# Sharing a kernel's row loads and stores between two DMA queues, and new places for ScalarE's and the last pair's steps

## The chip, the core and the metric

The kernel runs on one core of a Trainium2 chip. TensorE (PE) multiplies; VectorE (DVE), ScalarE (ACT) and GpSimd (POOL) do the elementwise work; SyncE (SP) only issues DMAs. ScalarE issues DMAs too, from its own instruction stream, so that an issue stands in line with its arithmetic. Each of the two has its own DMA queue. The metric is device time in microseconds (us), the median of the runs shown. A profile of one more execution goes with it: engine rows, DMA rows and the clock granted to TensorE.

## What is computed

`x` is 8192 x 128 and `adj` 8192 x 8192, both f32. `adj` is 268 MB and is read once. The reference, cut to what matters:

```python
h = h_add(h_mul(x, embed), embed_bias)                     # [8192, 128], row numbers: tanh, arctanh, norms
neigh = exp_map_zero(adj @ log_map_zero(h))                # the large product
out = h_mul(concatenate((x, neigh), axis=1), layer)        # projection, again with row numbers
out = h_add(out, layer_bias)
x = layernorm(x + out)                                     # residual, mean and variance of each row, no weights
```

## The kernel before

**Tiling.** `adj` is taken in 16 blocks of 512 rows, two blocks a *pair* (`m`, 8 pairs). A block is summed over 8192 columns in 16 *units* of 4 tiles, so a pair has 32 units (`n` from 0 to 31; `u` counts them through the kernel). Two units make a *step*, 512 rows by 1024 columns in four quadrants of 32 partitions, and 6 slots `a_in` hold steps. SyncE loads quadrants 0 and 1 of a step and ScalarE quadrants 2 and 3 (`load_adj`, L263), each once the slot's former units are multiplied (`unit_multiplied`).

**Per unit.** VectorE turns the unit in place (L328). From the second pair on, two of a unit's four tiles are split into two parts: ScalarE rounds them into `a_high` (L599), GpSimd takes the rest, `a_low` (L784), and TensorE multiplies the other two tiles plainly (L843) and the split ones with three products (L855 to L857). At its turn `n`, ScalarE rounds unit `n + 3` (`HIGH_AHEAD`); there are 4 buffers `a_high`.

**Per pair.** Each block's sums leave PSUM through ScalarE (`lift_block`, L670 and L671) and are projected by TensorE (L901, L902): the first block of pair `m` after unit 17 of the pair, the second after unit 1 of the next. Then a *chain* of small steps goes over 8 tiles of 128 rows: VectorE `sums`, ScalarE `v_tanh` (L695), VectorE `y` (from L486), ScalarE `squares` (L700), VectorE `log_argument`, ScalarE `log` (L645), VectorE `m_norm`, ScalarE `tanh` (L649), VectorE `coefs` (from L383), GpSimd `rest`, VectorE `residual` (L517), `variance`, `shift` (to L541), ScalarE `store` (scales the rows `y`, L707, and issues their DMAs, L712). The rows of `x` for the residual come by DMA into one buffer `x_rows` (`load_x`, L679), when the residual before has read it.

**What sets the order.** Every engine goes through the units in order, and a table gives the unit at which each engine takes a step of a chain (`PAIR_ACT`, `PAIR_DVE`, ...): the numbers are turns of that engine, and `AHEAD + k` is turn `k` of the pair after. A step whose input isn't ready holds up all that stands behind it on its engine. VectorE runs ahead of TensorE, as far as loaded steps allow. The last pair has two tables: `SHORT_*` for the chain of the pair before, and `LAST_*` for block 14; block 15 follows behind the loop, and the `store` of block 14 stands at turn 31 ahead of the lift of block 15.

```python
def refills(u):                            # ScalarE, at each even turn
    act.wait_ge(unit_multiplied, u)
    load_adj(act, *divmod(g, PAIR_STEPS), QUADS_OF_ACT)
```

Of the kernel before, what the change touches and what calls it, by code (L numbers as in the profile page):

```python
# [103 lines left out]
def graph_layer(nc, x, adj, embed, layer, embed_bias, layer_bias, out):  # L104
# [11 lines left out]
    with ExitStack() as ctx:  # L116
# [147 lines left out]

        def load_x_part(eng, n, quads):
# [41 lines left out]
        def _(sp):  # L307
            for n in range(X_PARTS):
                load_x_part(sp, n, range(QUADS) if n >= X_OF_BOTH else QUADS_OF_SP)
            for m in range(PAIRS):  # L310
                for s in range(PAIR_STEPS):
                    if m == 0 and s == JUNK_SLOT:
                        sp.wait_ge(u_reduced, PERIOD)
                    if m == 0 and s == X_SLOTS[0]:
                        sp.wait_ge(x_turned, PERIOD)
                        sp.wait_ge(x_squared, PERIOD)
                    wait(sp, unit_multiplied, PAIR_UNITS * m + 2 * (s - IN_SLOTS) + 2)
                    load_adj(sp, m, s, range(QUADS) if m == 0 and s < FILLED_BY_SP else QUADS_OF_SP)

# [264 lines left out]
        def _(act):  # L584
# [88 lines left out]
            def load_x(f):  # L673
                if f == 0:
                    act.wait_ge(L_made, PERIOD)
                else:
                    act.wait_ge(res_made, f)
                for q in range(QUADS):
                    act.dma_start(x_rows[R * q:R * (q + 1), :, :], x_v[f, q]).then_inc(x_landed, DMA)  # L679

            def front(m):
                hooks = [(FIRST_EVEN if m == 0 else EVEN_ACT, lambda: lift_block(2 * m))]
                if m > 0:
                    hooks.append((LOAD_X, lambda: load_x(m - 1)))
                if m == PAIRS - 1:
                    hooks.append((LAST_X, lambda: load_x(m)))
                return hooks

            def chain(c):
# [14 lines left out]
                def store():  # L704
                    act.wait_ge(s["shift_made"], c + 1)
                    for i, t in enumerate(tiles):
                        last = a.activation(y[:, t, :], y[:, t, :], ACT.Identity,  # L707
                                            bias=N.shift[:, i:i + 1], scale=N.scale[:, i:i + 1])
                    last.then_inc(out_made, 1)
# [223 lines left out]
```

## Time and profile before

| | us |
|---|---|
| median of 3 runs | 995.13 |
| lowest and highest | 993.33 and 995.71 |
| the profiled execution | 1003.18 |
| its span, first to last instruction | 1001.4 |
| TensorE busy in it | 896.8 (90%) |
| VectorE, GpSimd, ScalarE busy | 797.9, 618.0, 388.0 |

Busy time is an average over stages. What a change is worth is read from the stretch where it lies, and from what the engine that ends last waits for there.

### The profile page before, as it was taken

What the parts mean: (1) busy time and instruction counts of PE and PEld (TensorE: products, weight loads), DVE (VectorE), ACT (ScalarE), POOL (GpSimd) and SP (SyncE); (2) the same over time, 40 slices, a digit from 0 to 9 for tenths busy, and PEclk for the clock granted to TensorE, in tenths of its full rate; (3) what the DMA queues carried; (4) which work ended last, traced back from release to release, by engine and by line L of the source; (5) the groups of instructions that cost most, each with busy time, mean ns of one, the idle gap of its engine ahead of it and who ended that gap; (6) DMA issues with size and microseconds to landing.
All of it is one profiled execution on the core that took longest, in us unless ns stands there. A gap on an engine that the chain in (4) does not pass through costs nothing.

```text
span 1001.4 us, 10085 instructions
## 1 busy us (share of the span) xinstructions
PE 896.8 (90%) x3072; PEld 545.5 (54%) x3072; DVE 797.9 (80%) x1472; ACT 388.0 (39%) x682; POOL 618.0 (62%) x514
## 2 busy tenths in 40 slices
PE   6949999999999999989999999799997999798740
PEld 5814444666665666556665656466664666465430
DVE  4799997579796889597996989497967889389656
ACT  5951411344333543244344433253324434252322
POOL 5100022777885789487967878487957887477410
PEclk9969999999999999999999999899998999899975
DMA  9969999999999999999999999999999999999100
GB/s 207 205 162 330 282 334 320 308 313 345 322 328 285 328 336 336 307 284 337 328 335 295 333 346 331 263 312 330 319 321 260 327 322 325 271 270 245 42 11 11
DMA packets 297285, 282.02 MB, mean 282 GB/s; under 512 B 9872, under 2 KB 297232, under 8 KB 297232
## 3 DMA queue, kind: packets, MB, share of 16 engines
q10 hardware_dynamic: 152336, 141.38, 50.8%
q1 hardware_dynamic: 144896, 140.00, 50.2%
q8 instruction: 25, 0.41, 0.2%
q14 instruction: 28, 0.23, 0.1%
HBM read 277.15 MB, written 4.19 MB: 281 GB/s over the span
## 4 chain that ended last, share of the span: by engine, by line
PE 63%; DVE 16%; ACTq 9%; ACT 6%; POOL 2%; issue 2%; DMA 1%; DVEq 0%; POOLq 0%
PE psum L843 35%; PE psum L855 8%; PE psum L856 8%; PE psum L857 8%; DVE a_in L328 7%; ACTq L679 4%; ACTq L263 3%; ACT y L707 2%; PE psum L901 2%; POOL a_low L784 2%; ACTq L712 2%; ACT a_high L599 2%; DMA x_all<-x 1%; DVE L L418 1%; PE psum L880 1%
## 5 line engine op out<-in xcount | busy, mean ns | idle before, releaser
L784 POOL TENSOR_TENSOR a_low<-a_in,a_high 128x512 fp32r<-128x512 f32 x448 | 558.0, 1280 | 200.7 <-ACT a_high L599 199.8
L328 DVE STREAM_TRANSPOSE a_in<-a_in 128x2048 f32<-128x2048 f32 x256 | 570.7, 2281 | 8.5 <-DMA a_in<-adj 7.2
L843 PE MATMUL psum<-a_in,L 128*128 128x512 f32 x1152 | 539.9, 600 | 18.5 <-DVE L L418 14.5
L599 ACT ACTIVATE a_high<-a_in 128x1024 fp32r<-128x1024 f32 x224 | 234.7, 1059 | 390.1 <-issue 161.2
L843 PEld LDWEIGHTS psum<-a_in,L 128*128 128x128 f32 x1152 | 220.4, 193 | 211.1 <-issue 173.1
L855 PE MATMUL psum<-a_high,L_high 128*128 128x512 f32 x448 | 264.2, 590 | 37.1 <-POOL a_low L784 37.1
L856 PE MATMUL psum<-a_low,L_high 128*128 128x512 f32 x448 | 180.9, 404 | 0.0
L857 PE MATMUL psum<-a_high,L_low 128*128 128x512 f32 x448 | 179.7, 401 | 0.0
L855 PEld LDWEIGHTS psum<-a_high,L_high 128*128 128x128 f32 x448 | 85.7, 191 | 110.8 <-issue 100.0
L856 PEld LDWEIGHTS psum<-a_low,L_high 128*128 128x128 f32 x448 | 86.2, 192 | 60.0 <-issue 49.5
L857 PEld LDWEIGHTS psum<-a_high,L_low 128*128 128x128 f32 x448 | 85.7, 191 | 20.7
L791 POOL TENSOR_TENSOR L_low<-L,L_high 128x256 fp32r<-128x256 f32 x16 | 11.5, 732 | 126.5 <-ACT L_high L616 126.5
L486 DVE TENSOR_TENSOR psum<-psum,pair_far 128x8 f32<-128x8 f32 x7 | 1.2, 174 | 76.5 <-ACT psum L695 76.5
L901 PE MATMUL psum<-w_v,lifted 128*128 128x129 f32 x128 | 29.1, 318 | 10.6 <-ACT lifted L671 10.6
L707 ACT ACTIVATE y<-y,pair_far 128x128 f32<-128x128 f32 x56 | 22.3, 481 | 18.4 <-PE psum L857 14.8
L901 PEld LDWEIGHTS psum<-w_v,lifted 128*128 128x128 f32 x128 | 21.4, 200 | 13.1 <-ACT lifted L671 11.5
L616 ACT ACTIVATE L_high<-L 128x256 fp32r<-128x256 f32 x16 | 6.0, 410 | 54.6 <-issue 42.6
L383 DVE RECIPROCAL pair_far<-psum 128x8 f32<-128x8 f32 x7 | 1.5, 207 | 29.8 <-ACT psum L649 29.8
L661 ACT ACTIVATE L<-L,L_numbers 128x128 f32<-128x128 f32 x64 | 19.0, 387 | 13.1 <-DVE L_numbers L456 11.7
L649 ACT ACT_TABLE_LOAD x11 | 14.1, 1283 | 25.0 <-PE psum L857 17.4
L670 ACT ACTIVATE lifted<-psum 128x512 f32<-128x512 f32 x16 | 9.6, 597 | 35.0 <-issue 26.6
L771 POOL TENSOR_TENSOR y<-x_all 128x512 f32<-128x512 f32 x16 | 16.1, 1043 | 11.0 <-DMA x_all<-x 11.0
(197 smaller groups left out, 518.6 us busy)
## 6 DMA issues: line engine op xcount, KB each, us to landing
a_in<-adj SPq DMA_DIRECT2D x260, 512.0 KB, 9.9
a_in<-adj ACTq DMA_DIRECT2D x252, 512.0 KB, 12.4
x_rows<-x ACTq DMA_DIRECT2D x32, 128.0 KB, 11.8
x_all<-x SPq DMA_DIRECT2D x28, 128.0 KB, 5.2
out<-y ACTq DMA_DIRECT2D x28, 128.0 KB, 7.3
x_all<-x ACTq DMA_DIRECT2D x4, 128.0 KB, 6.4
out<-y ACTq DMA_DIRECT2D x8, 64.0 KB, 1.8
w_embed<-embed ACTq DMA_DIRECT2D x1, 64.0 KB, 2.6
```

Source lines behind the costliest of these rows:

```text
L263: eng.dma_start(a_in[slot][R * q:R * (q + 1), :, :], adj_v[m, j, k, q]).then_inc(step_landed[slot], DMA)
L328: v.transpose(unit, unit).then_inc(unit_turned, 1)
L599: a.activation(a_high[:, h % HIGH_SLOTS, :, :].rearrange("p i (g r) -> p g i r", r=R), a_in[slot][:, :, columns_of(at)].rearrange("p g (i ...
L679: act.dma_start(x_rows[R * q:R * (q + 1), :, :], x_v[f, q]).then_inc(x_landed, DMA)
L707: last = a.activation(y[:, t, :], y[:, t, :], ACT.Identity, bias=N.shift[:, i:i + 1], scale=N.scale[:, i:i + 1])
L712: act.dma_start(out_v[tiles.start // V_TILES, q, :, tiles.start % V_TILES::tiles.step, :], y[R * q:R * (q + 1), of(tiles), :])\
L784: last = g_e.tensor_tensor(a_low[slot][:, :, columns], a_in[slot][:, :, columns], rounded.bitcast(F32), ALU.subtract)
L843: last = t_e.matmul(bank, L[:, UNIT_TILES * w + i, :], a_in[slot][:, :, at + R * i:at + R * (i + 1)], start=begins and i == (SPLIT_TILES i ...
L855: t_e.matmul(acc[j], L_high[:, high, :], rounded, start=False, stop=False)
L856: t_e.matmul(bank, L_high[:, high, :], rest, start=False, stop=False)
L857: last = t_e.matmul(acc[j], L_low[:, tile, :], rounded, start=False, stop=ends and i == SPLIT_TILES - 1)
L901: t_e.matmul(ps_v[k][at], lifted[:, 0, P * t:P * (t + 1)], w_v[:, :], start=True, stop=True)
```

## The change

Stores and rows of `x` are shared: SyncE issues quadrants 0 and 1, ScalarE quadrants 2 and 3, each at a place of its own (`LOAD_X`, `STORE` in steps of SyncE; `LOAD_X_ACT`, `STORE_ACT` in turns of ScalarE). ScalarE scales two tiles at each of the turns 5 to 8 of the next pair instead of eight at turn 4. At a turn it rounds before it runs its hooks. Its `v_tanh`, `squares`, `log` and `tanh` come three turns earlier, VectorE's `residual`, `variance` and `shift` one later, and GpSimd's `rest` two earlier. The last pair's tables are new, and the `store` of block 14 goes behind the lift of block 15.

```diff
-FIRST_EVEN, EVEN_PE, EVEN_ACT, LOAD_X = 30, 17, 16, 6
+FIRST_EVEN, EVEN_PE, EVEN_ACT = 30, 17, 16
+STORED = 2
-PAIR_ACT = dict(lift=0, v_tanh=7, squares=12, log=17, tanh=22, store=AHEAD + 4)
-PAIR_DVE = dict(sums=6, y=11, log_argument=16, m_norm=21, coefs=26, residual=AHEAD, variance=AHEAD + 1,
-                shift=AHEAD + 2)
-PAIR_POOL = dict(rest=28)
-SHORT_ACT = dict(lift=0, v_tanh=7, squares=10, log=13, tanh=16, store=26)
-SHORT_DVE = dict(sums=6, y=10, log_argument=13, m_norm=16, coefs=19, residual=23, variance=24, shift=25)
-SHORT_POOL = dict(rest=21)
-LAST_X = 24
-LAST_ACT = dict(v_tanh=22, squares=25, log=27, tanh=29, store=31)
-LAST_DVE = dict(sums=21, y=24, log_argument=27, m_norm=29, coefs=31, residual=31, variance=31, shift=31)
+PAIR_ACT = dict(lift=0, v_tanh=4, squares=9, log=14, tanh=19,
+                store_0=AHEAD + 5, store_1=AHEAD + 6, store_2=AHEAD + 7, store_3=AHEAD + 8)
+PAIR_DVE = dict(sums=6, y=11, log_argument=16, m_norm=21, coefs=26, residual=AHEAD + 1, variance=AHEAD + 2,
+                shift=AHEAD + 3)
+PAIR_POOL = dict(rest=26)
+SHORT_ACT = dict(lift=0, v_tanh=4, squares=7, log=10, tanh=13, store_0=21, store_1=22, store_2=23, store_3=24)
+SHORT_DVE = dict(sums=6, y=9, log_argument=12, m_norm=15, coefs=18, residual=21, variance=22, shift=23)
+SHORT_POOL = dict(rest=19)
+LAST_ACT = dict(v_tanh=20, squares=23, log=26, tanh=28)
+LAST_DVE = dict(sums=22, y=25, log_argument=28, m_norm=30, coefs=31, residual=31, variance=31, shift=31)
+
+LOAD_X, STORE = 7, 10
+LOAD_X_ACT, STORE_ACT, LAST_X, SHORT_STORE = 4, 10, 25, 27
...
+        def load_x(eng, f, quads):
+            wait(eng, res_made, f)
+            for q in quads:
+                eng.dma_start(x_rows[R * q:R * (q + 1), :, :], x_v[f, q]).then_inc(x_landed, DMA)
+
+        def store(eng, c, quads):
+            tiles = tiles_of(c)
+            eng.wait_ge(out_made, c + 1)
+            for q in quads:
+                eng.dma_start(out_v[tiles.start // V_TILES, q, :, tiles.start % V_TILES::tiles.step, :],
+                              y[R * q:R * (q + 1), of(tiles), :]).then_inc(stored, DMA)
...
+                    if m > 0 and s == LOAD_X:
+                        load_x(sp, m - 1, QUADS_OF_SP)
+                    if m > 1 and s == STORE:
+                        store(sp, m - 2, QUADS_OF_SP)
                     wait(sp, unit_multiplied, PAIR_UNITS * m + 2 * (s - IN_SLOTS) + 2)
...
                     refills(u)
-                    run(hooks, n)
                     if u + HIGH_AHEAD in SPLITS:
                         high(u + HIGH_AHEAD)
+                    run(hooks, n)
...
                 if m > 0:
-                    hooks.append((LOAD_X, lambda: load_x(m - 1)))
+                    hooks.append((LOAD_X_ACT, lambda: load_x(act, m - 1, QUADS_OF_ACT)))
+                if m > 1:
+                    hooks.append((STORE_ACT, lambda: store(act, m - 2, QUADS_OF_ACT)))
                 if m == PAIRS - 1:
-                    hooks.append((LAST_X, lambda: load_x(m)))
+                    hooks.append((LAST_X, lambda: load_x(act, m, QUADS_OF_ACT)))
+                    hooks.append((SHORT_STORE, lambda: store(act, m - 1, QUADS_OF_ACT)))
...
+            def tail():
+                lift_block(BLOCKS - 1)
+                for name, action in chain(PAIRS - 1):
+                    if name not in LAST_ACT:
+                        action()
+                store(act, PAIRS - 1, QUADS_OF_ACT)
```

On ScalarE the start of a pair, from the third on, reads as follows before. `a_high<-a_in` is the rounding for one unit, `a_in<-adj` a refill, `y<-y` the scaling, `psum<-psum` the `v_tanh`; L263, L712 and L679 are DMA issues.

```order
L263 DMA a_in<-adj 32x16x256 x2
L707 ACTIVATE y<-y,pair_far 128x128 x8
L712 DMA out<-y 32x8x128 x4
L599 ACTIVATE a_high<-a_in 128x16x2x32 x2
L263 DMA a_in<-adj 32x16x256 x2
L679 DMA x_rows<-x 32x8x128 x4
L599 ACTIVATE a_high<-a_in 128x16x2x32
L695 ACTIVATE psum<-psum 128x8
```

The same place on ScalarE after the change, from turn 4 of the pair on:

```order
L623 ACTIVATE a_high<-a_in 128x16x2x32
L272 DMA x_rows<-x 32x8x128 x2
L714 ACTIVATE psum<-psum 128x8
L623 ACTIVATE a_high<-a_in 128x16x2x32
L727 ACTIVATE y<-y,pair_far 128x128 x2
L267 DMA a_in<-adj 32x16x256 x2
L623 ACTIVATE a_high<-a_in 128x16x2x32
L727 ACTIVATE y<-y,pair_far 128x128 x2
L623 ACTIVATE a_high<-a_in 128x16x2x32
L727 ACTIVATE y<-y,pair_far 128x128 x2
```

Eight scalings, four stores and four loads of rows stood between few roundings; now two loads stand behind a rounding, the scalings go two by two between roundings, and two stores follow at turn 10.

Behind the last unit ScalarE had, from the `tanh` of block 14 on (L649), its scaling and stores ahead of the lift of block 15 (`lifted<-psum`):

```order
L649 ACT_TABLE_LOAD
L649 ACTIVATE psum<-psum 128x4
L707 ACTIVATE y<-y,block_far 128x128 x4
L712 DMA out<-y 32x4x128 x4
L670 ACTIVATE lifted<-psum 128x4x4x32
L671 ACTIVATE lifted<-psum 128x4x4x32
```

and has after the change, at the same place of the same engine:

```order
L673 ACT_TABLE_LOAD
L673 ACTIVATE psum<-psum 128x4
L694 ACTIVATE lifted<-psum 128x4x4x32
L695 ACTIVATE lifted<-psum 128x4x4x32
L727 ACTIVATE y<-y,block_far 128x128 x4
L278 DMA out<-y 32x4x128 x2
```

The lift has moved ahead of the scaling, and two of four stores have gone to SyncE.

## Rows read from the trace of the kernel before

**Rows 1.** The page's head: the span.

```profile
span 1001.4 us, 10085 instructions
```

**Rows 2.** TensorE's waits: for whom, us in total, times, longest us.

```profile
PE psum L855 <- POOL a_low L784: 37.1, 14, 6.2
PE psum L901 <- ACT lifted L671: 10.6, 2, 10.2
```

**Rows 3.** TensorE's timeline: the projection after unit 1 of pairs 1, 2, 7; last product.

```profile
188.07 0.38 PE L901 MATMUL psum<-w_v,lifted 128*128 128x129 f32 x2
...
291.26 0.39 PE L901 MATMUL psum<-w_v,lifted 128*128 128x129 f32 x2
...
838.50 0.39 PE L901 MATMUL psum<-w_v,lifted 128*128 128x129 f32 x2
...
960.58 0.39 PE L857 MATMUL psum<-a_high,L_low 128*128 128x512 f32 x1
```

**Rows 4.** ScalarE's timeline at the start of pair 6: start us, us, what; idle before.

```profile
736.26 3.19 ACT L707 ACTIVATE y<-y,pair_far 128x128 f32<-128x128 f32 x8 [3.54 <-issue]
739.48 2.55 ACTq L712 DMA_DIRECT2D out<-y  x4
742.13 1.06 ACT L599 ACTIVATE a_high<-a_in 128x1024 fp32r<-128x1024 f32 x1 [2.68 <-issue]
...
743.53 2.22 ACTq L263 DMA_DIRECT2D a_in<-adj  x1
745.79 8.55 ACTq L679 DMA_DIRECT2D x_rows<-x  x4
754.45 1.06 ACT L599 ACTIVATE a_high<-a_in 128x1024 fp32r<-128x1024 f32 x1 [10.31 <-issue]
```

**Rows 5.** GpSimd's timeline at the same place.

```profile
755.58 14.83 POOL L784 TENSOR_TENSOR a_low<-a_in,a_high 128x512 fp32r<-128x512 f32 x12 [7.35 <-ACT a_high L599]
```

**Rows 6.** TensorE's timeline at the same place.

```profile
758.20 0.77 PE L855 MATMUL psum<-a_high,L_high 128*128 128x512 f32 x1 [5.83 <-POOL a_low L784]
```

**Rows 7.** Windows: length, busy by engine (instructions), PE clock, DMA share, GB/s.

```profile
185.00:287.00 102.00, 102.00 (x349) 62.99 (x348) 83.63 (x139) 40.35 (x57) 83.84 (x68) 1.00 1.10 321
...
515.00:545.00 30.00, 28.69 (x93) 17.23 (x92) 21.56 (x25) 11.40 (x17) 18.97 (x16) 1.00 1.12 296
545.00:605.00 60.00, 58.78 (x200) 35.89 (x199) 50.96 (x84) 25.60 (x41) 49.80 (x42) 1.00 1.10 341
```

**Rows 8.** Issues of x rows (L679): count, ns least/median/most, first and last start.

```profile
L679 ACTq DMA_DIRECT2D x_rows<-x x32: 318/1549/3297, 203.5 to 931.0; - x32
```

**Rows 9.** SyncE's waits, its longest.

```profile
SPq L263 <- PE psum L857: 630.0, 106, 13.1
```

**Rows 10.** VectorE's waits.

```profile
DVE psum L486 <- ACT psum L695: 76.8, 8, 15.2
DVE pair_far L383 <- ACT psum L649: 29.8, 7, 4.9
...
DVE a_in L328 <- DMA a_in<-adj: 7.2, 4, 2.2
```

**Rows 11.** Windows: from the last pair's first turn to block 14's shift.

```profile
817.30:966.40 149.10, 126.13 (x401) 74.87 (x399) 113.36 (x279) 52.46 (x88) 93.91 (x76) 0.95 0.81 213
```

**Rows 12.** ScalarE's timeline at the end.

```profile
966.44 1.65 ACT L707 ACTIVATE y<-y,block_far 128x128 f32<-128x128 f32 x4 [9.28 <-DVE block_far L541]
968.12 1.80 ACTq L712 DMA_DIRECT2D out<-y  x4
970.02 0.60 ACT L670 ACTIVATE lifted<-psum 128x512 f32<-128x512 f32 x1 [1.94 <-issue]
...
997.82 1.80 ACTq L712 DMA_DIRECT2D out<-y  x4
```

**Rows 13.** TensorE's and VectorE's timelines at the end.

```profile
971.16 0.80 PE L901 MATMUL psum<-w_v,lifted 128*128 128x129 f32 x2 [10.19 <-ACT lifted L671]
...
974.79 0.16 DVE L471 COPY block_far<-psum 128x4 f32<-128x4 f32 x1 [8.39 <-PE psum L902]
```

More of the change, by code:

```diff
@@ L316, in _ @@
                         sp.wait_ge(x_squared, PERIOD)
+                    if m > 0 and s == LOAD_X:
+                        load_x(sp, m - 1, QUADS_OF_SP)
+                    if m > 1 and s == STORE:
+                        store(sp, m - 2, QUADS_OF_SP)
                     wait(sp, unit_multiplied, PAIR_UNITS * m + 2 * (s - IN_SLOTS) + 2)
                     load_adj(sp, m, s, range(QUADS) if m == 0 and s < FILLED_BY_SP else QUADS_OF_SP)
+            load_x(sp, PAIRS - 1, QUADS_OF_SP)
+            for c in range(PAIRS - 2, PAIRS + 1):
+                store(sp, c, QUADS_OF_SP)
+            sp.wait_ge(stored, QUADS * DMA * len(CHAINS))
         @block.vector
@@ L671, in lift_block @@
                 a.activation(squares, turned, ACT.Square).then_inc(block_copied, 1)
[L673 to L679, printed above, removed]
             def front(m):
@@ L702, in squares, with scale @@
                     last.then_inc(s["y_squared"], 1)
-                def store():
+                def scale(part):
                     act.wait_ge(s["shift_made"], c + 1)
-                    for i, t in enumerate(tiles):
+                    for i in range(STORED * part, STORED * (part + 1)):
+                        t = tiles[i]
                         last = a.activation(y[:, t, :], y[:, t, :], ACT.Identity,
                                             bias=N.shift[:, i:i + 1], scale=N.scale[:, i:i + 1])
-                    last.then_inc(out_made, 1)
-                    act.wait_ge(out_made, c + 1)
-                    for q in range(QUADS):
-                        act.dma_start(out_v[tiles.start // V_TILES, q, :, tiles.start % V_TILES::tiles.step, :],
-                                      y[R * q:R * (q + 1), of(tiles), :])\
-                            .then_inc(stored, DMA)
+                    if i == n - 1:
+                        last.then_inc(out_made, 1)
                 lift = (("lift", lambda: lift_block(CHAINS[c][0] + 1)),) if CHAINS[c][1] == 2 else ()
@@ L718, in chain @@
                                ("log", lambda: take_log(N, s, "log_asked", "log_taken", c)),
-                               ("tanh", lambda: take_tanh(N, s, c)), ("store", store))
+                               ("tanh", lambda: take_tanh(N, s, c))) + \
+                    tuple((f"store_{i}", lambda i=i: scale(i)) for i in range(n // STORED))
+            def tail():
[4 more added lines that the diff above has]
+                store(act, PAIRS - 1, QUADS_OF_ACT)
             act.dma_start(w_embed[:, 0:D], embed).then_inc(embed_in, DMA)
@@ L756, in _ @@
                       for w in range(PERIOD)]
-            schedule(blocks, first, front, chain, PAIR_ACT, SHORT_ACT, LAST_ACT, lambda: lift_block(BLOCKS - 1))
-            act.wait_ge(stored, QUADS * DMA * len(CHAINS))
+            schedule(blocks, first, front, chain, PAIR_ACT, SHORT_ACT, LAST_ACT, tail)
+            store(act, PAIRS, QUADS_OF_ACT)
         @block.gpsimd
```

## The prediction

> **What bounds the kernel now.** I read the page's head first, then TensorE's waits, then one late pair in the timelines, then the end.
>
> TensorE is the engine to follow: from the second pair on it works without a gap where nothing holds it. In the window 185 to 287 it is busy for all of its 102 us at the full clock, 2.4 GHz [rows 7]. The projection after unit 1 marks a pair: it starts at 188.07 in pair 1 and at 291.26 in pair 2, so an unheld pair takes 103.19 us [rows 3]. Less some 3.5 us for its two projections that is 3.11 us for a unit.
>
> It is held, though. Its largest wait is for `a_low`, 37.1 us in 14 times [rows 2], and from the projection of pair 2 to that of pair 7 it takes 547.24 us [rows 3], where five unheld pairs would take 515.95. So **31.3 us** are lost in pairs 2 to 6. From the projection of pair 7 to the end of the last product are 838.50 to 960.97, 122.47 us [rows 3]; unheld it would be a pair less two units, 103.19 - 6.22 = 96.97. So **25.5 us** are lost in pair 7. A gap costs more than itself, since after it the clock granted is for a while 1.2 GHz: the whole span's waits for `a_low`, 37.1, don't make up these 56.8.
>
> Where the gap of pair 6 comes from stands in ScalarE's timeline [rows 4]. Its rounding for one unit is due every 3.11 us. Here it scales eight tiles (3.19 us), issues four stores (2.55), rounds at 742.13, and then issues a refill (2.22) and four loads of `x_rows`, which take 8.55 us to issue. The next rounding but one starts at 754.45. GpSimd had nothing to do for 7.35 us, starts at 755.58 and then runs twelve subtractions in one go [rows 5]; TensorE waits 5.83 us until 758.20 [rows 6]. What leeway there is, I work out so: a rounding for unit n + 3 can start when unit n does, and is used 1.7 us into unit n + 3, 11.0 us later; 1.06 us of rounding and two subtractions (14.83 / 12 = 1.24 each) leave about 7.4 us. ScalarE was some 13 us late, TensorE waited for 5.8: that agrees.
>
> **The end** is a chain. The last product ends at 960.97; ScalarE scales and stores block 14 first, at 966.44 and 968.12, and lifts block 15 only at 970.02 [rows 12], so that TensorE projects at 971.16 after 10.19 us of waiting, and VectorE has the sums at 974.79 [rows 13]. From there to the end of the span, 1001.4 [rows 1], are 26.6 us of small steps one behind another.
>
> **The change part by part.** *The start of a pair.* At turn 4 ScalarE now refills, rounds, and issues two loads of rows instead of four behind eight scalings and four stores. An issue took between 0.32 and 3.30 us, median 1.55 [rows 8]; how long it takes beside an evenly filled queue no row shows. So two cost between 0.6 and 6.6 us; I take 3.1, as the median, since these issues were long where the queue already held four stores. The next rounding is then some 3 to 4 us late (loads 3.1, `v_tanh` 0.2, part of a refill), against 7.4 of leeway; at 6.6 it is about 7, just inside. Scaling two tiles is a quarter of 3.19, 0.80 us a turn; with 1.06 of rounding and half a refill ScalarE has some 1 us left in each turn, so it catches up from turn 5 to 9. The two stores at turn 10 cost half of 2.55 and stand behind that turn's rounding. I keep 0.8 us for each of pairs 2 to 6, **4 of 31.3**; bounds: 0, and half of it, 15.6, where issues stay long.
>
> *SyncE* gets the other half. Ahead of its refill of step 7 stand two row loads, ahead of that of step 10 two stores and a wait for the scaling of turn 8. Its queue waited 630 us for TensorE [rows 9], so its own time is free; behind it are the quadrants of later steps. VectorE waited for landings in 7.2 us of the whole run [rows 10], so the few us are covered by what is loaded ahead; without that cover up to 6.6 us a pair would show.
>
> *The order of the chain.* VectorE waited 76.8 us for `v_tanh` (eight times, up to 15.2) and 29.8 for `tanh` [rows 10]. `v_tanh` now stands at turn 4 ahead of the scaling, so at VectorE's turn 11 it should be there: these waits go, VectorE turns units earlier, and the other lateness in these pairs goes with it. What is late next is nothing on TensorE's path in pairs 2 to 6.
>
> *Pair 7* has the least room. VectorE's work from its first turn at 817.30 to the shift of block 14 at 966.40 is 113.36 us [rows 11], more than TensorE's 103.19. It began some 15 us ahead (TensorE starts the pair 6.2 before 838.50, at 832.3), so about 118 us are there for 113.4: it fits if nearly no wait is left, and the last roundings are barely in time. I keep **5 of 25.5**; bounds 0 and 13.
>
> *The end.* The lift of block 15 takes 1.1 us from 970.02 to the projection at 971.16; now it starts when the last product ends: 10.19 becomes 1.2, a gain of 9.0. Two queues share the final four stores (1.80 us), which gains 0.9. VectorE may still be busy with block 14 when the projection is done; I give back 1.5. Projection at the full clock instead of 1.2 GHz would gain up to 1.8 of its 3.6 us. Together **10.2**, between 5 and 12.
>
> *At nothing* I cost the rounding ahead of a lift: the lift comes 1.06 us later, while TensorE has two units, 6.2 us, from the end of a block to its projection, of which refill, rounding and lift use about 3.7. Without this cover it costs 1.06 at each of 14 projections, 15 us. `rest` two turns earlier is covered by the same 7.4 us of leeway. The number of table loads is the same in both orders.
>
> **The sum.** 1003.18 - 27.3 - 20.5 - 10.2 = 945.2 for an execution like the profiled one. That one was 8.05 us above the median of the runs shown. If these 8 us are part of the losses that go, the median comes to 945; if they are elsewhere, to 937. I take the middle, **941**. With all losses of pairs 2 to 7 gone and the full 8 us off it would be 928.
>
> **The rivals.** *The transfers become the bound.* A pair is 64 loads of 512 KB, 33.55 MB. With rows and stores on their way (515 to 545) all queues moved 296 GB/s, of which 1.05 MB weren't `adj`, so 7.83 MB in 30 us; with none, at 545 to 605, 341 GB/s at a DMA share as high [rows 7], so the other 25.7 MB take 75.4 us. That makes 105.4 us for a pair against TensorE's 103.2. For it: the two are 2% apart. Against: VectorE hardly waits for landings, and the loss can be taken for some pairs from what is loaded ahead. If it shows in all of pairs 2 to 7, 6 x 2.2 = 13 us: 954, with gaps that lower the clock up to 962. The Trainium skill, "DMA: Bandwidth & Descriptors", section "Issuing engines are not separate DMA queues", speaks for this rival: DMAs of several issuing engines run on the same 16 engines and interleave, so a second issuer saves only the time of issuing. By that rule the change lowers no transfer time, and 105.4 stays; the two windows bear it out so far as the rate never goes far beyond 341.
>
> *The issues stay long.* ScalarE's queue is just refilled when the two loads come; if each takes 3.3 us and the refill as well, the rounding is late by 8 to 9 us and half of the gaps stay: +11.6, 953.
>
> *Pair 7 doesn't fit.* If half its waits stay, +8, and block 14 delays block 15 by some 3 more: 952.
>
> *Slower than before.* SyncE's wait for the scaling stands ahead of its refill of step 10. If the scaling came so late that steps run out, TensorE would stand still, which makes ScalarE, paced by TensorE, later again. To use up all that is gained, about 54 us, it must cost 9 us in each of six pairs. Steps land some 15 us ahead of use (the lead of pair 7 above), so the fourth scaling would have to come 24 us after unit 8. ScalarE's worst lateness was 13 us, with twice the issues in front.
>
> **Chances.** Forecast 0.57, with its own range 931 to 950; transfers 0.15; long issues 0.10; pair 7 0.13; slower 0.02; something else that leaves it the same or slower 0.03. The range 929 to 962 holds all the faster cases but their outer parts. The runs of before differ by 0.24%, so 0.3%, 3 us, is about what can be told from no change: faster 0.95, same 0.02, slower 0.03.
>
> **What the profile after would show.** Right: projections of neighbouring pairs 103 to 105 us apart; waits for `a_low` under 12 us; VectorE's waits for `v_tanh` under 15; issues of `x_rows` under 2 us in the median; the last product near 910 to 915 and the projection of block 15 within 3 us of it; the clock at 2.4 GHz through pairs 2 to 6. The transfers: pairs 105 to 107 apart, VectorE waiting for landings for tens of us. Long issues: gaps at unit 9 or 10 of each pair, with ScalarE standing in L272. Pair 7: even pairs, and waits from unit 20 on. The forecast is wrong if row loads delay the step loads on both queues at once, or if the profiled execution's extra 8 us lie in what stays.

## The result and the profile after

| | before | after |
|---|---|---|
| median, us | 994.23 (4 runs, 992.98 to 995.71) | 964.60 (4 runs, 961.11 to 966.13) |
| profiled execution, us | 1003.18 | 964.89 |

The ratio is 0.9703, interval 0.9666 to 0.9739: faster, by 29.6 us where 54 were forecast, and 2.6 us outside the range. In what follows "lost" is, as in the prediction, what five pairs (2 to 6) take beyond 515.95 us. Some executions of a kernel take 1.5% or more longer than its fastest; ratios are of the others, medians of all.

The span of the kernel after [rows 1], and TensorE's waits [rows 2]; columns as there:

```profile
span 963.1 us, 10085 instructions
```

```profile
PE psum L925 <- ACT lifted L695: 13.4, 6, 4.0
PE psum L879 <- POOL a_low L808: 5.6, 3, 2.5
```

The wait that led the list, 37.1 us for `a_low`, is down to 5.6. Yet the pairs are not even. TensorE's timeline after, the projection after unit 1 of pairs 1 to 7 and the last product [rows 3]:

```profile
186.40 0.38 PE L925 MATMUL psum<-w_v,lifted 128*128 128x129 f32 x2
...
289.60 0.38 PE L925 MATMUL psum<-w_v,lifted 128*128 128x129 f32 x2
...
393.07 0.39 PE L925 MATMUL psum<-w_v,lifted 128*128 128x129 f32 x2
...
497.73 0.38 PE L925 MATMUL psum<-w_v,lifted 128*128 128x129 f32 x2
...
603.62 0.39 PE L925 MATMUL psum<-w_v,lifted 128*128 128x129 f32 x2
...
715.86 0.38 PE L925 MATMUL psum<-w_v,lifted 128*128 128x129 f32 x2
...
827.41 0.38 PE L925 MATMUL psum<-w_v,lifted 128*128 128x129 f32 x2
...
931.09 0.39 PE L881 MATMUL psum<-a_high,L_low 128*128 128x512 f32 x1
```

The differences are 103.2, 103.5, 104.7, 105.9, 112.2 and 111.6 us: pair 1 is unheld, pairs 2 to 4 lose 0.3, 1.5 and 2.7, and pairs 5 and 6 are as slow as before. Pairs 2 to 6 take 537.81, so 21.9 us are lost. Pair 7 takes 104.07 from its projection to the end of the last product (931.48), 7.1 more than the 96.97 it needs; behind it 31.6 us are left, before 40.4. So of the 38.3 us that the profiled execution gained, 18.4 are pair 7's (25.5 lost before), 9.4 those of pairs 2 to 6, 8.8 the end's, and 1.7 lie ahead of pair 2.

Windows of pairs 2 to 6 after, with the columns of [rows 7]:

```profile
286.00:390.00 104.00, 104.00 (x356) 64.33 (x355) 88.23 (x141) 44.27 (x68) 84.72 (x69) 1.00 1.11 335
390.00:494.00 104.00, 102.93 (x351) 63.38 (x350) 88.26 (x141) 41.59 (x64) 84.04 (x68) 1.00 1.11 330
494.00:600.00 106.00, 103.95 (x354) 63.84 (x353) 89.29 (x142) 42.78 (x65) 83.20 (x68) 1.00 1.11 325
600.00:712.00 112.00, 106.54 (x352) 65.70 (x351) 91.98 (x143) 43.42 (x66) 85.62 (x70) 0.97 1.11 315
712.00:824.00 112.00, 107.42 (x355) 65.93 (x355) 90.23 (x142) 43.89 (x66) 84.38 (x68) 0.97 1.11 310
```

Read the last column downwards. A pair moves 34.6 MB (33.55 of `adj` and 1.05 of rows), so 103.2 us need 335 GB/s; the rate falls from 335 to 310, at a DMA share of 1.11 throughout, so the share does not tell a good rate from a bad one. The kernel before has the same rates in its last two windows:

```profile
600.00:712.00 112.00, 105.32 (x354) 65.05 (x353) 91.22 (x143) 43.82 (x66) 86.25 (x71) 0.97 1.11 311
712.00:824.00 112.00, 106.01 (x353) 65.12 (x352) 89.57 (x143) 43.48 (x66) 84.35 (x69) 0.97 1.11 308
```

The rate of a whole pair is its bytes over its time (34.6 MB in 112 us are 309 GB/s), so it doesn't say what held the pair. A window in which TensorE is busy throughout does say something: below 335 GB/s, more is used there than lands, and the difference comes out of what is loaded ahead.

VectorE's waits after [rows 10], and SyncE's [rows 9]:

```profile
DVE a_in L352 <- DMA a_in<-adj: 85.9, 49, 4.6
...
DVE psum L510 <- ACT psum L714: 3.3, 2, 3.0
```

```profile
SPq L267 <- PE psum L881: 357.2, 96, 7.2
...
SPq L278 <- ACT y L727: 70.1, 9, 24.6
```

VectorE no longer waits for `v_tanh` (3.3 us instead of 76.8); it stands at landings, 85.9 us instead of 7.2. SyncE still waits 357.2 us for TensorE, so its own time was free; of the 70.1 for scalings, 60.1 lie ahead of the last three stores, and none of the others is longer than 2.5. DMA issues after [rows 8]: count, ns least/median/most, first and last start.

```profile
L272 SPq DMA_DIRECT2D x_rows<-x x16: 482/1642/4282, 187.5 to 897.0; - x16
L272 ACTq DMA_DIRECT2D x_rows<-x x16: 317/1014/3623, 195.7 to 913.7; - x16
```

```profile
L267 SPq DMA_DIRECT2D a_in<-adj x260: 311/490/5756, 18.7 to 894.5; - x130
L267 ACTq DMA_DIRECT2D a_in<-adj x252: 318/708/4586, 45.0 to 894.5; - x126
```

On ScalarE the issues of rows became shorter in the median, 1.01 us instead of 1.55; SyncE's take 1.64, both under the 2 us forecast. The longest grew, from 3.30 to 4.28, and a refill's issue now takes up to 5.76 us. What that does stands in ScalarE's timeline in pair 5, and TensorE's beside it [rows 4, 6]:

```profile
651.40 4.38 ACTq L267 DMA_DIRECT2D a_in<-adj  x1
...
655.81 3.34 ACTq L267 DMA_DIRECT2D a_in<-adj  x1
659.25 1.06 ACT L623 ACTIVATE a_high<-a_in 128x1024 fp32r<-128x1024 f32 x1 [4.49 <-issue]
...
660.21 0.58 ACT L694 ACTIVATE lifted<-psum 128x512 f32<-128x512 f32 x1
660.69 0.59 ACT L695 ACTIVATE lifted<-psum 128x512 f32<-128x512 f32 x1
```

```profile
661.33 0.80 PE L925 MATMUL psum<-w_v,lifted 128*128 128x129 f32 x2 [4.01 <-ACT lifted L695]
```

The two issues of turn 16's refill end at 659.15 and hold that turn's rounding and lift, and TensorE waits 4.01 us at unit 17. Together they take 7.7 us here; in pairs 1 to 4 those of the same refill took 1.5, 3.9, 5.1 and 5.5. TensorE's gaps in pair 5 are this one and 1.45 us for `a_low`; the other 3.6 of its 9.0 lost us lie behind them, where the clock granted falls (0.97 over the window, and a projection of two takes 0.80 us instead of 0.38). The end, ScalarE's timeline and TensorE's and VectorE's [rows 12, 13]:

```profile
931.51 0.60 ACT L694 ACTIVATE lifted<-psum 128x512 f32<-128x512 f32 x1 [3.46 <-PE psum L881]
...
937.34 1.65 ACT L727 ACTIVATE y<-y,block_far 128x128 f32<-128x128 f32 x4 [4.74 <-DVE block_far L565]
939.02 0.86 ACTq L278 DMA_DIRECT2D out<-y  x2
...
960.25 0.86 ACTq L278 DMA_DIRECT2D out<-y  x2
```

```profile
932.65 0.49 PE L925 MATMUL psum<-w_v,lifted 128*128 128x129 f32 x2 [1.17 <-ACT lifted L695]
```

```profile
937.22 0.15 DVE L495 COPY block_far<-psum 128x4 f32<-128x4 f32 x1
```

The lift waits 1.17 instead of 10.19; but VectorE, busy with block 14, takes the sums 4.6 us after the projection began, before 3.6.

### The profile page after: what moved, and what is told of

It reads as the page before. It is cut to its first block, busy times and chain, and to the rows that moved or that the text cites. A ratio compares the mean times of both kernels' runs of the same rounds, so it can differ in the third digit from the quotient of the medians.

```text
span 963.1 us, 10085 instructions
## 1 busy us (share of the span) xinstructions
PE 889.7 (92%) x3072; PEld 542.3 (56%) x3072; DVE 800.8 (83%) x1472; ACT 386.1 (40%) x682; POOL 618.9 (64%) x514
## 4 chain that ended last, share of the span: by engine, by line
PE 73%; DVE 13%; ACTq 5%; ACT 4%; issue 2%; POOL 1%; DMA 1%; DVEq 0%
PE psum L867 41%; PE psum L880 9%; PE psum L879 9%; PE psum L881 9%; DVE a_in L352 5%; ACTq L267 4%; PE psum L925 2%; ACT a_high L623 2%; PE psum L904 1%; POOL a_low L808 1%; DVE L L442 1%; PE psum L912 1%; ACTq L278 1%; PE psum L926 1%; ACT y L727 1%
## 5 line engine op out<-in xcount | busy, mean ns | idle before, releaser
L352 DVE STREAM_TRANSPOSE a_in<-a_in 128x2048 f32<-128x2048 f32 x256 | 575.6, 2288 | 87.2 <-DMA a_in<-adj 85.9
L867 PE MATMUL psum<-a_in,L 128*128 128x512 f32 x1152 | 540.0, 600 | 15.7 <-DVE L L442 14.5
L880 PE MATMUL psum<-a_low,L_high 128*128 128x512 f32 x448 | 178.8, 399 | 0.0
L881 PE MATMUL psum<-a_high,L_low 128*128 128x512 f32 x448 | 177.1, 395 | 0.0
L925 PE MATMUL psum<-w_v,lifted 128*128 128x129 f32 x128 | 29.9, 324 | 13.4 <-ACT lifted L695 13.4
L727 ACT ACTIVATE y<-y,pair_far 128x128 f32<-128x128 f32 x56 | 24.2, 481 | 0.0
L926 PEld LDWEIGHTS psum<-ones,lifted 128*128 128x128 f32 x128 | 20.7, 203 | 0.0
L904 PE MATMUL psum<-w_embed,lifted 128*128 128x129 f32 x128 | 18.2, 287 | 1.2 <-ACT lifted L645 1.2
L837 POOL TENSOR_TENSOR x_rows<-x_rows,squared 128x512 f32<-128x512 f32 x14 | 17.9, 1282 | 1.1
## 6 DMA issues: line engine op xcount, KB each, us to landing
a_in<-adj SPq DMA_DIRECT2D x260, 512.0 KB, 10.9
a_in<-adj ACTq DMA_DIRECT2D x252, 512.0 KB, 13.1
out<-y ACTq DMA_DIRECT2D x14, 128.0 KB, 12.8
```

Source lines behind the costliest of these rows:

```text
L352: v.transpose(unit, unit).then_inc(unit_turned, 1)
L727: last = a.activation(y[:, t, :], y[:, t, :], ACT.Identity, bias=N.shift[:, i:i + 1], scale=N.scale[:, i:i + 1])
L867: last = t_e.matmul(bank, L[:, UNIT_TILES * w + i, :], a_in[slot][:, :, at + R * i:at + R * (i + 1)], start=begins and i == (SPLIT_TILES i ...
L880: t_e.matmul(bank, L_high[:, high, :], rest, start=False, stop=False)
L881: last = t_e.matmul(acc[j], L_low[:, tile, :], rounded, start=False, stop=ends and i == SPLIT_TILES - 1)
L904: last = t_e.matmul(ps_u[k % 2][:, i // 2, i % 2, :], lifted[:, k % 2, P * i:P * (i + 1)], w_embed[:, :], start=True, stop=True)
```

## The experiments

Theory A: ScalarE stands in issues, so its roundings and lifts are late. Theory B: the transfers set the pace. C and D are forms of B: C, the rate depends on the place in `adj`; D, a lag builds up in the transfers until the queues are full. A ratio is to the kernel before on the same chip; "after" is the changed kernel. A small edit here is a diff against it, unless another kernel is named.

### The lift first, the hooks first

```diff
+                    run([h for h in hooks if h[1] in lifts], n)
                     refills(u)
...
-                    run(hooks, n)
+                    run([h for h in hooks if h[1] not in lifts], n)
```

> The changed kernel, with the lift of a block run ahead of the refill and the rounding of its turn. Theory A (ScalarE stands in DMA issues of a full queue, and the lift behind them comes too late for the projection; the data themselves are there in time): TensorE's 13.4 us of waits for the lifted block fall under 3, the clock stays up after unit 17, and the time falls by 15 to 25 us, to 940 to 950. Theory B (the transfers are the bound, the projection is only where it shows): the waits move to a_low or to the turned units, and the time stays within 5 us of 964.6.

973.36 us, ratio 0.9776 (0.9725 to 0.9827), lost 24.2, a time of neither branch. TensorE's waits in it:

```profile
PE psum L886 <- POOL a_low L815: 23.5, 16, 3.5
...
PE psum L932 <- ACT lifted L696: 1.2, 1, 1.2
```

The lift's wait is gone and comes back as waits for `a_low`. The other order:

```diff
                     refills(u)
+                    run(hooks, n)
                     if u + HIGH_AHEAD in SPLITS:
                         high(u + HIGH_AHEAD)
-                    run(hooks, n)
```

> The changed kernel, with hooks ahead of the rounding again, as before the change. Theory A: each late lift comes 1.06 us earlier, so the waits for the lifted block fall from 13.4 to some 8 us, but the row loads at turn 4 now stand ahead of a rounding: 955 to 966. Theory B: no difference, 962 to 967.

974.03 us, 0.9787 (0.9730 to 0.9844), lost 24.2; `a_low` 22.8 us. Neither order gains on the change's 0.9703; what stands first on ScalarE chooses which wait shows.

### The sharing undone, the tail alone

SyncE's `load_x` and `store` are removed, and every one of ScalarE's issues all quadrants:

```diff
-load_x(act, m - 1, QUADS_OF_ACT)
+load_x(act, m - 1, range(QUADS))
```

> The changed kernel with sharing undone: ScalarE alone issues all loads of rows (at turn 4) and all stores (at turn 10); scaling by twos, the hooks and the end stay changed. Theory A: ScalarE stands longer in issues, the gaps at unit 9 come back in part and the lifts are later still: 975 to 990. Theory B: the same bytes over the same engines, 960 to 968.

1012.37 us, 1.0098 (1.0045 to 1.0151), lost 44.4: without the sharing the rest of the change gains nothing, and the time lies above both branches. The tail alone is an edit of the kernel before; `tail` takes the place of the lift behind the loop:

```diff
-LAST_ACT = dict(v_tanh=22, squares=25, log=27, tanh=29, store=31)
+LAST_ACT = dict(v_tanh=22, squares=25, log=27, tanh=29)
+            def tail():
+                lift_block(BLOCKS - 1)
+                for name, action in chain(PAIRS - 1):
+                    if name not in LAST_ACT:
+                        action()
```

> The kernel before, with one part of the change: the lift of block 15 ahead of the scaling and the stores of block 14. Both theories: the 10.19 us that TensorE waits for the lift become about 1.2, and the time falls by 7 to 10 us, to 984 to 988, as VectorE is still at block 14 for a while.

990.87 us, 0.9949 (0.9908 to 0.9990). Its profile has 32.1 us from the last product to the end, instead of 40.4; the time moved by less than the 7 to 10 us expected.

### Where the falling rate comes from

```diff
-adj_v[m, j, k, q]
+adj_v[PAIRS - 1 - m, j, k, q]
```

> The changed kernel with the row blocks of adj read in the opposite order (the last pair of blocks first), so that the outputs stand under the wrong rows; nothing else differs. The changed kernel's pairs take 103.2, 103.5, 104.7, 105.9, 112.2 and 111.5 us from pair 1 to pair 6. Theory C, the rate of the transfers depends on where in adj the rows lie: the slow pairs come first, some 112 us in pairs 1 and 2 and 103 in pairs 5 and 6; the sum stays near 965 us. Theory D, a lag of the transfers builds up over time whatever is read: pairs 5 and 6 stay at 110 to 113 us and pair 1 at 103, about 965 us.

965.16 us, 0.9738 (0.9659 to 0.9816); pairs 103.4, 103.4, 103.4, 105.5, 111.8, 108.6. Theory C falls: the late pairs are slow whatever they read. Next, both queues are emptied once (`DRAINED = (5 * PAIR_STEPS,)`, in `load_adj`):

```diff
+            if g in DRAINED:
+                for before in range(g - IN_SLOTS + 1, g):
+                    eng.wait_ge(step_landed[before % IN_SLOTS], QUADS * DMA * (before // IN_SLOTS + 1))
```

> The changed kernel in which both engines that issue loads wait once, before the first step of pair 5, until all steps issued before have landed, so that the queues are empty at that point. Theory D, a lag that builds up (one of the transfer engines falls behind the others, the queues fill and the issues block): the empty queues end it; up to 10 us are lost once there, and pair 6 and most of pair 5 after it go back to 103 to 106 us; about 960 to 968 us in all. Theory B, the transfers simply carry no more than some 310 GB/s there: nothing is given back, pairs 5 and 6 stay at 111 us or more and the loss stands on top, 970 to 978 us.

956.23 us, 0.9644 (0.9554 to 0.9735). Pair 4, in which the wait falls (565 to 576.5), takes 115.3; pairs 5 and 6 then take 103.7 and 104.6, and their windows read

```profile
600.00:712.00 112.00, 111.72 (x381) 68.99 (x380) 92.65 (x151) 45.76 (x67) 92.53 (x75) 1.00 1.11 327
712.00:824.00 112.00, 110.85 (x388) 69.19 (x387) 95.45 (x147) 47.39 (x70) 89.49 (x73) 1.00 1.11 331
```

A wait that only costs in itself gives something back: 327 and 331 GB/s where 315 and 310 stood. So the low rate is no limit of the transfers, and B as it is written for this run falls. The run's interval overlaps that of the change, but on the same chip every execution took 960.5 or less, and of the kernel with `adj` reversed 963.7 or more. The wait emptied the queues and also gave VectorE its lead back: at the projection of pair 5 it had ended the turn of the next unit 19.0 us ahead, in the kernel after 11.6. Which of the two helps, this run doesn't tell. Four smaller waits:

```diff
+DRAINED = tuple(range(48, 112, 16))
...
+                for before in range(g - IN_SLOTS + 1, g - 1):
```

> The changed kernel in which both issuing engines wait, before the first step of each of the pairs 3 to 6, until all steps but the last one issued before have landed: a smaller wait than the one in the run that emptied the queues once, and four of them. Theory D: each wait lets the slowest of the transfer engines catch up by some of its lag, for 0 to 4 us a time; no pair takes more than 107 us, 948 to 958 us. If only quite empty queues end the lag, or the gain of the one wait came from something else: four waits are lost on top of the changed kernel, 965 to 980 us.

959.06 us, 0.9662 (0.9594 to 0.9730), pairs up to 109.4. On the same chip the changed kernel itself gave 964.22, 0.9705 (0.9628 to 0.9783); the two are not told apart, and neither branch came.

> The changed kernel once more, on the chip of these runs: 960 to 968 us, pairs 5 and 6 at 110 to 113 us.

### Whose queue

ScalarE's two hooks for rows are removed, and SyncE issues them whole:

```diff
-load_x(sp, m - 1, QUADS_OF_SP)
+load_x(sp, m - 1, range(QUADS))
-store(sp, m - 2, QUADS_OF_SP)
+store(sp, m - 2, range(QUADS))
```

> The changed kernel in which SyncE alone issues the x rows and the stores up to the last pair's; ScalarE issues its two quadrants of each refill and no rows. The traffic is the same. Theory A, ScalarE's standing in the issues of rows costs the time: ScalarE is rid of eight issues a pair of 1 to 4 us, its lifts and roundings come in time, pairs 4 to 7 lose some 3 us less each, about 953 us. Theory D, the queues fill because the transfers are uneven and have no room to catch up: the refills' issues block ScalarE all the same, pairs 5 and 6 stay at 110 us or more, 960 to 968 us.

1033.41 us, 1.0392 (1.0290 to 1.0495). ScalarE's time in issues fell from 324 to 99 us (sums of its issue rows behind 180 us), and the kernel lost 76.5 in pairs 2 to 6. Theory A's 953 us did not come with ScalarE freed of these issues, nor did D's 960 to 968: the edit brought in a cost of its own, which hides what the issues alone cost. The page's DMA rows (KB each, median us from issue to landing) show what took its place:

```profile
a_in<-adj SPq DMA_DIRECT2D x260, 512.0 KB, 14.0
a_in<-adj ACTq DMA_DIRECT2D x252, 512.0 KB, 11.9
```

After the change these are 10.9 and 13.1. A step needs both halves, so the fuller queue sets its landing. With the refills in SyncE's queue too:

```diff
-load_adj(act, *divmod(g, PAIR_STEPS), QUADS_OF_ACT)
-load_adj(sp, m, s, range(QUADS) if m == 0 and s < FILLED_BY_SP else QUADS_OF_SP)
+load_adj(sp, m, s, QUADS_OF_SP if m == 0 and FILLED_BY_SP <= s < IN_SLOTS else range(QUADS))
```

> The changed kernel in which SyncE issues all four quadrants of every refill, of the x rows and of the stores up to the last pair's; ScalarE issues nothing between its fill and its last x rows. Theory A, ScalarE's standing in issues costs the time (its rounding and lifts come late): pairs 5 and 6 go back to 103 to 105 us and pair 7 to some 103, about 940 to 945 us. Theory B, the transfers set the pace of pairs 5 and 6: these pairs stay at 110 us or more, now with TensorE and VectorE waiting for landings, and the time stays at 960 us or more, above it if one queue carries less than two.

1350.12 us, 1.3631 (1.3519 to 1.3743). A window of it:

```profile
390.00:494.00 104.00, 70.87 (x214) 38.29 (x212) 55.62 (x77) 29.98 (x50) 52.84 (x43) 0.96 1.12 216
```

One queue fed by one engine carries 216 GB/s, so this run does not tell A from B. The Trainium skill, "DMA: Bandwidth & Descriptors", section "Issuing engines are not separate DMA queues", says that a second issuer saves only the time of issuing. Here a second issuer with its queue takes the same loads from 216 to 335 GB/s; whether it is the queue or SyncE's issuing (1,098 us of it behind 180 us) that holds at 216, and so whether that rule fails here, is open.

### The rows' traffic, and how it is issued

No x rows behind the first pair's and no stores of the first six chains, on SyncE likewise:

```diff
-                if m > 0:
+                if m == 1:
                     hooks.append((LOAD_X_ACT, lambda: load_x(act, m - 1, QUADS_OF_ACT)))
-                if m > 1:
-                    hooks.append((STORE_ACT, lambda: store(act, m - 2, QUADS_OF_ACT)))
```

> The changed kernel without the loads of x rows after the first pair's and without the stores of the first six chains (these rows are missing from the output, and the residual uses the first pair's rows); the refills of adj stay as they are. That takes 2,048 packets of 512 bytes a pair out of 34,816, 6 per cent of the packets and 3 per cent of the bytes. Theory B, the transfers set the pace in packets: pairs 5 and 6 fall by 6 per cent to some 105 us, about 948 us. In bytes: by 3 per cent to some 108.5 us, about 956 us. Theory A, only the issue time on ScalarE counts: four issues of some 2 us a pair fewer on it, 2 to 5 us a pair in pairs 4 to 7, about 952 us.

948.77 us, 0.9556 (0.9476 to 0.9636). Pairs 2 to 4 take 103.2, pairs 5 and 6 105.5 and 106.9: lost 6.0. The time alone doesn't tell the branches apart (948 and 952 lie too near), and with hardly any rows left something is still lost in the late pairs. The same gain comes with all traffic in place, when each engine issues one quadrant at a time:

```diff
-LOAD_X, STORE = 7, 10
-LOAD_X_ACT, STORE_ACT, LAST_X, SHORT_STORE = 4, 10, 25, 27
+LOAD_X, STORE = (7, 10), (13, 15)
+LOAD_X_ACT, STORE_ACT, LAST_X, SHORT_STORE = (7, 13), (19, 23), 25, 27
...
-                    hooks.append((STORE_ACT, lambda: store(act, m - 2, QUADS_OF_ACT)))
+                    hooks += [(at, lambda q=q: store(act, m - 2, (q,))) for at, q in zip(STORE_ACT, QUADS_OF_ACT)]
```

> The changed kernel with the rows spread over the pair: each engine issues one quadrant of x rows or of a store at a time (SyncE ahead of its steps 7, 10, 13 and 15, ScalarE at units 7, 13, 19 and 23) in place of two at once. The traffic is the same. If bursts of rows fill the queues, the issues of more than 2 us go and pairs 4 to 6 fall to 103 to 106 us, about 950 us. Theory D, what counts is the sum of the traffic and the lag that it leaves: pairs 5 and 6 stay at 109 to 112 us, 960 to 968 us.

949.73 us, 0.9558 (0.9493 to 0.9624), lost 3.1: the first branch. Which of the rows it is, three kernels on one chip tell: x rows one by one, `LOAD_X, STORE = (7, 10), 13` and `LOAD_X_ACT, STORE_ACT = (7, 13), 19`; stores one by one, `7, (13, 15)` and `4, (19, 23)`; neither, `7, 13` and `4, 19`.

> The changed kernel with only the x rows spread (SyncE one quadrant ahead of step 7 and one ahead of 10, ScalarE at units 7 and 13); the stores stay two at once, later (step 13, unit 19), behind them. If two x quadrants at once are what fills the queues: pairs 1 to 5 at 103 to 104 us as in the run with both spread, about 950 us. If the stores' two at once do it as much: pairs 5 and 6 at 107 us or more, about 958 us.

> The changed kernel with only the stores spread and later (SyncE one quadrant ahead of step 13 and one ahead of 15, ScalarE at units 19 and 23); the x rows stay two at once at step 7 and unit 4. If the x rows' two at once fill the queues: pairs 5 and 6 stay at 107 us or more, about 958 us. If the stores, or their standing three steps behind the x rows, do it: pairs 5 and 6 fall to 103 to 106 us, about 950 us.

> The changed kernel with two numbers changed: the stores ahead of step 13 and at unit 19 in place of 10 and 10, two at once as before, so that six steps lie between the x rows and the stores in place of three. If what counts is that both bursts come within six steps and the queues have no time between them: pairs 5 and 6 fall to 103 to 107 us, about 952 us. If each burst of two counts by itself: pairs 5 and 6 stay at 109 to 112 us, about 963 us.

| | stores two at once | stores one by one |
|---|---|---|
| x rows two at once | 971.37, 0.9735 (0.9644 to 0.9825) | 946.65, 0.9514 (0.9457 to 0.9571) |
| x rows one by one | 974.52, 0.9768 (0.9679 to 0.9856) | 949.73, 0.9558 (on another chip, above) |

It is the stores: by the ratios 22 us in the first row of the table and 21 in the second, and nothing for the x rows. Later stores alone gain nothing. "One by one" also puts each engine's second store later, at step 15 and unit 23; the two are not parted. The one profile of the 946.65 is of its slowest execution (958.09), with pairs 5 and 6 at 107.3 and 111.7; the windows below are of a second run. Windows over the rows on their way in pair 4, each with a few us at its ends without them, after: x rows, then stores.

```profile
500.00:524.00 24.00, 24.00 (x79) 14.52 (x78) 21.69 (x36) 10.59 (x17) 16.44 (x14) 1.00 1.11 315
524.00:545.00 21.00, 21.00 (x68) 12.39 (x67) 16.04 (x26) 8.28 (x23) 14.39 (x13) 1.00 1.11 314
```

The kernel with x rows one by one, x rows in part and then stores:

```profile
499.00:532.00 33.00, 33.00 (x108) 20.07 (x107) 29.96 (x55) 16.55 (x36) 25.02 (x21) 1.00 1.11 326
540.00:569.00 29.00, 29.00 (x106) 18.49 (x105) 20.18 (x30) 12.08 (x15) 19.96 (x16) 1.00 1.11 312
```

The kernel with stores one by one: x rows, stores, and a stretch without either.

```profile
500.00:524.00 24.00, 24.00 (x86) 15.00 (x86) 21.60 (x41) 9.51 (x14) 16.55 (x14) 1.00 1.11 317
540.00:582.00 42.00, 42.00 (x146) 26.15 (x145) 33.69 (x37) 17.79 (x20) 33.50 (x29) 1.00 1.11 336
582.00:600.00 18.00, 18.00 (x60) 11.05 (x59) 17.45 (x42) 5.58 (x7) 16.12 (x14) 1.00 1.10 341
```

TensorE is busy without a gap in all seven. Stores two at once: 312 and 314 GB/s; one by one: 336 (334 from the first store's packet to the last, 548 to 582). X rows lower the rate as well (315 to 326), but only for part of the pair. In the kernel after, rows of both kinds are on their way for 45 us at about 315, which puts the transfers 45 x (335 - 315) / 335 = 2.7 us behind; the other 58 us, at 341 at best, bring back 1.0. That is an estimate of 1.7 us a pair, taken from what is loaded ahead. With the stores one by one only 24 us at 317 are left: 1.3 us behind, and 79 us at 336 to 341 bring back 0.2 to 1.4. The traces agree in size: at the projections of pairs 2 to 5 VectorE had ended the turn of the next unit 15.7, 13.5, 12.4 and 11.6 us ahead in the kernel after (in pair 5 at 592.05, for 603.62), and 15.2, 14.3, 13.4 and 12.8 with the stores one by one.

### Smaller stores, earlier rows, and the version with stores one by one

Each quadrant of a store in two halves of 64 KB (`STORE = (10, 12, 13, 15)`, `STORE_ACT = (11, 15, 19, 23)`):

```diff
-                      y[R * q:R * (q + 1), of(tiles), :]).then_inc(stored, DMA)
+                      y[R * q:R * (q + 1), first:first + BLOCK_TILES, :]).then_inc(stored, DMA)
```

> The changed kernel with each quadrant of a store cut into two halves of 64 KB, one issued at a time (SyncE ahead of the steps 10, 12, 13 and 15, ScalarE at units 11, 15, 19 and 23); the x rows stay two at once, early. If the burst of a store is what the transfers cannot make good: pairs 1 to 5 at 103 to 104 us, pair 6 below 108 us, 938 to 945 us. If one quadrant at a time is already small enough: as the run with the stores spread by quadrants, 943 to 950 us. If more issues cost more than they spread: 950 us or more.

971.93 us, 0.9791 (0.9734 to 0.9849): the third branch. Pairs 1 to 4 take 103.4, pairs 5 and 6 108.6 and 110.8. Smaller is not what helps; these stores also begin three steps earlier, nearer to the x rows, and there are four for each queue. Which of these undoes the gain was not tried. The account by windows doesn't foresee it either: in pair 4 these stores are on their way at 340 GB/s (524 to 582), and yet pair 5 loses 5.4.

> The kernel with only the stores spread by quadrants once more, for an undisturbed profile and five more rounds: 943 to 950 us, pairs 1 to 4 at 103 to 105 us, pairs 5 and 6 at 103 to 110 us.

951.36 us, 0.9556 (0.9525 to 0.9587), beside the halves on one chip. Pairs 1 to 5 take 103.4, pair 6 106.2, lost 3.9. Pairs 5 and 6 in windows, and VectorE's wait for landings:

```profile
600.00:712.00 112.00, 112.00 (x391) 69.86 (x390) 96.75 (x161) 46.36 (x71) 90.71 (x74) 1.00 1.11 334
712.00:824.00 112.00, 109.84 (x372) 67.32 (x371) 95.77 (x144) 43.20 (x66) 87.86 (x71) 1.00 1.11 325
```

```profile
DVE a_in L352 <- DMA a_in<-adj: 70.6, 45, 3.1
```

That wait is nearly as large as after the change (85.9), while pairs 2 to 6 lose 3.9 us instead of 21.9: VectorE works ahead of TensorE, and its wait costs nothing by itself as long as that lead lasts.

With all rows one by one and the last pair's x rows early (steps 7 and 8, units 4 and 6):

> The kernel with all rows spread, and in the last pair the x rows earlier again (steps 7 and 8, units 4 and 6), where VectorE waited 6.9 us for GpSimd's rest of the rows. If that wait cost TensorE its time in the last pair (108.9 us to the end): 3 to 6 us off, 944 to 947 us. If VectorE's own work in the last pair is the bound: no change, 949 to 951 us.

951.29 us, 0.9576 (0.9515 to 0.9636). Against the profile of the kernel with all rows one by one pair 7 takes 4.5 us less and pair 6 4.4 more; the time did not move. The simplest of the three, stores one by one, beats the change by 13 to 18 us in the medians.

## Why the prediction was wrong

The profiled execution was to take 945.2 and took 964.89. By terms: pairs 2 to 6 keep 21.9 us where 4 were kept, 17.9 more; pair 7 keeps 7.1 for 5, 2.1 more; the end gains 8.8 for 10.2, 1.4 less; the start of pair 2 came 1.7 earlier (289.60 for 291.26). 945.2 + 17.9 + 2.1 + 1.4 - 1.7 = 964.9.

*The step that failed* is under SyncE: that row loads and stores in both queues are "covered by what is loaded ahead", since "VectorE waited for landings in 7.2 us of the whole run". The cover lasted for three pairs. Where stores are issued two at once in each queue the rate is 314 GB/s where 335 are used, the lead shrinks from pair to pair, the issues of refills grow, and pairs 5 and 6 gained nothing (112.2 and 111.6; before 111.7 and 112.0). With the stores one by one the same pairs take 103.4 and 106.2. With it fell the sentence under the order of the chain that "What is late next is nothing on TensorE's path in pairs 2 to 6": next late were landings and, behind long issues, lifts. The 7.2 us were weak evidence: VectorE was late itself then, by 76.8 us for `v_tanh`, and could hardly show that landings were late. With that wait gone it stood at landings for 85.9.

*The rival that came true* is "The transfers become the bound", given 0.15. Its mechanism and its sign (VectorE waiting for landings for tens of us) were seen, and its 2.2 us a pair are near the 1.7 from the windows; the sign alone is weak, as the version with stores one by one shows it too. Its 13 us for even pairs was too little: the loss is small while the lead lasts and 9.0 and 8.4 a pair behind, where issues grow long enough to hold up ScalarE and the gaps lower the clock. The rule of the Trainium skill cited there ("DMA: Bandwidth & Descriptors", section "Issuing engines are not separate DMA queues"), that a second issuer saves only the time of issuing, agrees with the rates of these two pairs (311 and 308 GB/s before, 315 and 310 after).

*The start of a pair.* The waits for `a_low` fell to 5.6 us and the rows' issues stayed under 2 us in the median, as forecast. But the sum watched `x_rows` alone; it is the refills' issues that grew, up to 5.76 us.

*At nothing* stood the rounding ahead of a lift. TensorE waits 13.4 us for lifts, since refill, rounding and lift need more than 6.2 us when the refill's issues alone take 5.5 to 7.7, as in pairs 4 to 7; the sum had about 3.7 for all three. Yet putting the lift first gained nothing: the order is not the cause.

*The order of the chain* took the wait for `v_tanh` away as said (76.8 to 3.3 us), and *pair 7* keeps 7.1 us for the 5 forecast. *The end*: the lift gained its 9.0; VectorE's block 14 gave back 1.0 of them.

*From the profiled execution to the median* half of 8.05 us was taken off; after, the two are 0.3 us apart, which makes 4 us of the miss. Where the 8 us lay is not shown: in the changed kernel's second run the profiled execution was 7.0 us below its median, so this term is chance.

Shown: without the sharing nothing is gained (ratio 1.0098), two stores at once instead of one by one cost 21 to 22 us at the later place (13 to 18 in the medians against the change as it is), the place in `adj` and ScalarE's order are not the cause, and the late pairs can run at 327 and 331 GB/s. Argued, from windows and leads that agree in size: that the stores' lower rate uses up the lead. Open: what fills the queues without the rows and with stores by halves, and why two stores lower the rate. The Trainium skill, "DMA: Bandwidth & Descriptors", section "Queues, rings and completion order", says that a DMA's semaphore increment lands only after every earlier write of that transfer engine, across its queues; stores right behind one another in both queues could then hold up landings. That is a guess; no run here tests it.

## What to carry to other kernels

When a stall is taken off an engine, look at what that engine will wait for next, and do not take its small wait of before as proof of room: an engine that is late can hide that its input is late. Where transfers run within 2% of the pace that is asked of them, compare the GB/s of windows with and without each kind of traffic, and sum the deficit over a whole pass against the lead. Here it paid to divide the small transfers so that both queues carry the same, and to issue stores of 128 KB between large loads one at a time, apart; halves of 64 KB, begun earlier, did not.

## What the runs showed of the hardware

A window's DMA share was 1.10 to 1.13 at 216, 310 and 341 GB/s alike. An issue of a 512 KB load took 0.3 us or up to 5.8 us on the same engine. One queue fed by SyncE alone moved 216 GB/s, two moved 335. After one wait that emptied both queues the windows of the next two pairs read 327 and 331 GB/s instead of 315 and 310. With TensorE busy throughout, windows with two 128 KB stores at once in each queue moved 312 and 314 GB/s, with one at a time 336, without rows 341.
